# Recurrent loop of a graph network: ScalarE's bias input adds the two cell terms, GpSimd halves the state, and half B's gates are computed before half A's

**Trace summary.** The page is one execution under the profiler, slowest core; times in us unless marked ns, Lnnn a source line. Parts: engine busy times, 40 slices in busy tenths (PEclk is TensorE's granted clock), DMA queues, the critical chain, the costliest instruction groups (busy, mean ns, idle before and its releaser), DMA issues. The chain is left out here.

```text
span 3571.3 us, 122686 instructions
## 1 busy us (share of the span) xinstructions
PE 2845.4 (80%) x44164; PEld 2032.0 (57%) x44164; DVE 2064.7 (58%) x10857; ACT 1154.8 (32%) x5313; POOL 999.1 (28%) x1406
## 2 busy tenths in 40 slices
PE   8798677777777777777576697469997978997985
PEld 6555577777777777777433333245554644554653
DVE  4476666666666666666554544225654554654562
ACT  0133344444444444444222233101114631112651
POOL 0265000000000000000073000017863527882530
PEclk9899555555555555555598655786777986876997
DMA  0233000000000000000052000003321223331210
GB/s 11 85 103 91 1 0 0 0 0 0 0 0 0 0 0 0 0 0 0 18 161 80 18 0 12 23 28 88 91 77 37 61 62 90 92 91 29 60 42 8
DMA packets 121110, 130.09 MB, mean 36 GB/s; under 512 B 74403, under 2 KB 93015, under 8 KB 120551
## 3 DMA queue, kind: packets, MB, share of 16 engines
q0 software_dynamic: 87040, 87.83, 9.2%
q1 hardware_dynamic: 31714, 37.24, 3.5%
q10 hardware_dynamic: 2306, 4.41, 0.3%
HBM read 124.83 MB, written 3.84 MB: 36 GB/s over the span
## 5 line engine op out<-in xcount | busy, mean ns | idle before, releaser
L673 PE MATMUL lstm_ps_b<-lstm_h_hi,lstm_w_rec 128*128 128x1 f16 x7584 | 390.5, 167 | 285.8 <-DVE lstm_h_hi L774 285.8
L673 PEld LDWEIGHTS lstm_ps_b<-lstm_h_hi,lstm_w_rec 128*128 128x128 f16 x7584 | 300.2, 105 | 337.7 <-DVE lstm_h_hi L774 337.7
L819 POOL TENSOR_TENSOR l_h_all<-lstm_o_scaled,lstm_tanh_c 128x2 f32 x632 | 124.5, 197 | 1276.7 <-DVE lstm_h_hi L774 1276.7
L763 DVE SCALAR_TENSOR_TENSOR lstm_terms_a<-lstm_acted_a 128x4 f32<-128x4 f32 x632 | 103.3, 164 | 403.4 <-ACT lstm_acted_a L725 403.4
L673 PE MATMUL lstm_ps_a<-lstm_h_hi,lstm_w_rec 128*128 128x1 f16 x7584 | 334.4, 167 | 0.0
L725 ACT ACTIVATE lstm_acted_a<-lstm_ps_a 128x6 f32<-128x6 f32 x632 | 111.2, 176 | 653.6 <-PE lstm_ps_a L681 653.6
L673 PEld LDWEIGHTS lstm_ps_a<-lstm_h_hi,lstm_w_rec 128*128 128x128 f16 x7584 | 295.9, 105 | 0.0
L1698 POOL DMA_INDIRECT mess_rows<-table,mess_index x170 | 215.6, 1268 | 249.2 <-DVE mess_index L1786 233.8
L778 DVE SCALAR_TENSOR_TENSOR lstm_h_lo<-lstm_tanh_c,lstm_o_scaled,lstm_h_hi 128x1 f16<-128x1 f32 x1264 | 274.5, 217 | 0.0
L1409 POOL DMA_INDIRECT scores_left<-table,scores_index x170 | 210.8, 1240 | 190.6 <-DVE scores_index L1497 151.0
L1411 POOL DMA_INDIRECT scores_right<-table_r,scores_index x170 | 209.7, 1234 | 51.8 <-issue 37.8
(11 more groups left out here) (375 smaller groups left out, 8151.8 us busy)
## 6 DMA issues: line engine op xcount, KB each, us to landing
gin_attr<-edge_attr SPq DMA_DIRECT2D x85, 125.0 KB
sums_dst_row<-dst_row SPq DMA_DIRECT2D x17, 312.5 KB, 3.5
sums_prev_row<-prev_row SPq DMA_DIRECT2D x17, 312.5 KB, 4.4
scores_attr<-small_attr_t SPq DMA_DIRECT2D x170, 15.6 KB, 2.6
scores_left<-table,scores_index POOLq DMA_INDIRECT x170, 4.2
scores_right<-table_r,scores_index POOLq DMA_INDIRECT x170, 3.9
mess_rows<-table,mess_index POOLq DMA_INDIRECT x170, 4.1
sums_rows<-x_table,sums_index POOLq DMA_INDIRECT x85
```

Of the source, the lines that this page charges most:

```text
L673: ins = pe.matmul(out[:, at:at + 1], w_rec[:, k, part, m:m + P], h_hi[:, before, k:k + 1], start=False, stop=False, skip_group_check=True)
L763: return dve.scalar_tensor_tensor(out=terms[:], in0=acted[:, 0:2, :], scalar=1.0, in1=acted[:, 2:4, :], op0=ALU.add, op1=ALU.mult)
L819: pool.tensor_tensor(mem.h_all[:, :, bass.ds(t + u, 1)].rearrange("p k one -> p (k one)"), o_scaled[:, u, 0:3:2], tanh_c[:, u, 0:3:2], ALU ...
```

**Starting point.**

| what | value |
|---|---|
| time, median of 3 runs (lowest to highest) | 3563.41 us (3555.12 to 3571.49) |
| the profiled execution's own time | 3573.11 us |
| its span in the profile | 3571.3 us |
| mean granted TensorE clock, whole span | 0.68 of full speed |
| PE (matmul) busy | 2845.4 us, 80% of the span |
| PEld (weight load) busy | 2032.0 us, 57% |
| DVE (VectorE) busy | 2064.7 us, 58% |
| ACT (ScalarE) busy | 1154.8 us, 32% |
| POOL (GpSimd) busy | 999.1 us, 28% |

**Computes.**

```python
def lstm_unbatched(x, Wih, Whh, bih, bhh):
    xW = x @ Wih.T + (bih + bhh)
    def step(carry, xt):
        h, c = carry
        gates = xt + h @ Whh.T
        i, f, g, o = jnp.split(gates, 4)
        c = jax.nn.sigmoid(f) * c + jax.nn.sigmoid(i) * jnp.tanh(g)
        h = jax.nn.sigmoid(o) * jnp.tanh(c)
        return ((h, c), h)
    _, hs = jax.lax.scan(step, init, xW)
    return hs
agg = jax.ops.segment_sum(x[src], dst, num_segments=N_NODES)
h = jax.nn.relu(agg @ W_gcn.T + b_gcn)
z = lstm_unbatched(h, Wih_e, Whh_e, bih_e, bhh_e)     # 10 units
out = lstm_unbatched(z, Wih_d, Whh_d, bih_d, bhh_d)   # 256 units
```

**Modification.** The cell's tanh is no longer taken from a stored cell. ScalarE computes `tanh(0.5 * term0 + term1)` from the two terms, with the second term as the bias column of the activation; since a bias is one column, A and Z become two activations. VectorE still adds the cell, into `cells`, after the terms, and GpSimd multiplies it by 0.5 into the place where the next step's terms read it. TensorE's order is turned round: first all that needs only B's state (21 matmuls, for A's and B's gates and B's output gate), then, once A's state is there, the rest of B's gates and B's output gate (12), then the rest of A's and Z's (12), then A's output gate (7). ScalarE and VectorE handle B before A in the same way. TensorE now also waits for A's gates of the step before to have been read.

```diff
--- before.py
+++ after.py
@@ -46,8 +46,9 @@
 ONES = (96, 97)
 XE_HI = list(range(52, 92))
 XE_LO = list(range(98, P)) + list(range(20, 30))
-C_ONE = 80.0
+C_ONE = 40.0
 SATURATE = 60.0
+APART = 8
 
 
 VECS = ['L0_gnn_b_gcn', 'L1_gnn_b1', 'L1_gnn_b2', 'L1_gnn_bn1_gamma', 'L1_gnn_bn1_beta', 'L1_gnn_bn1_mean',
@@ -625,8 +626,9 @@
         z_in = ph.sb("z_in", [P, UL], F16)
         z_hi = ph.sb("z_hi", [P, 1], F16)
         h_hi, h_lo = ph.sb("h_hi", [P, 2, KF], F16), ph.sb("h_lo", [P, 2, KF], F16)
-        acted_a, acted_b = ph.sb("acted_a", [P, 4, 2]), ph.sb("acted_b", [P, 4, 1])
-        terms_a, terms_b = ph.sb("terms_a", [P, 2, 2]), ph.sb("terms_b", [P, 2, 1])
+        acted = ph.sb("acted", [P, 4, 3])
+        terms = ph.sb("terms", [P, 2, 3])
+        cells, halves = ph.sb("cells", [P, 3]), ph.sb("halves", [P, 3])
         acted_oa, acted_ob = ph.sb("acted_oa", [P, 2]), ph.sb("acted_ob", [P, 1])
         o_scaled, tanh_c = ph.sb("o_scaled", [P, UL, 3]), ph.sb("tanh_c", [P, UL, 3])
         ps_a, ps_b = ph.ps("ps_a", [P, 2, 512]), ph.ps("ps_b", [P, 2, 512])
@@ -635,7 +637,8 @@
         a_ready, oa_ready, b_ready, ob_ready = (ph.sem(n) for n in ("a_ready", "oa_ready", "b_ready", "ob_ready"))
         a_acted, oa_acted, b_acted, ob_acted = (ph.sem(n) for n in ("a_acted", "oa_acted", "b_acted", "ob_acted"))
         a_terms, b_terms, oa_scaled, ob_scaled = (ph.sem(n) for n in ("a_terms", "b_terms", "oa_scaled", "ob_scaled"))
-        a_cell, b_cell, a_tanh_c, b_tanh_c = (ph.sem(n) for n in ("a_cell", "b_cell", "a_tanh_c", "b_tanh_c"))
+        new_cells, halved = ph.sem("new_cells"), ph.sem("halved")
+        a_tanh_c, z_tanh_c, b_tanh_c = (ph.sem(n) for n in ("a_tanh_c", "z_tanh_c", "b_tanh_c"))
         a_hi, a_lo, b_hi, b_lo, z_split, z_ready = (ph.sem(n) for n in ("a_hi", "a_lo", "b_hi", "b_lo", "z_split", "z_ready"))
         h_kept = ph.sem("h_kept")
         block = ph.block()
@@ -683,32 +686,34 @@
                         return ins
 
                     O = (3,)
+                    pe.wait_ge(a_acted, t + u + 1)
+                    pe.wait_ge(b_hi, t + u + 1)
+                    by_hi(a, 0, 1)
+                    by_hi(b, 1, 1)
+                    pe.wait_ge(b_lo, t + u + 1)
+                    by_lo(b, 1, 1)
+                    by_lo(a, 0, 1)
+                    by_hi(ob, 1, 1, O)
+                    by_lo(ob, 1, 1, O)
                     pe.wait_ge(a_hi, t + u + 1)
                     by_hi(b, 1, 0)
+                    pe.wait_ge(a_lo, t + u + 1)
+                    by_lo(b, 1, 0).then_inc(b_ready, 1)
+                    by_hi(ob, 1, 0, O)
+                    by_lo(ob, 1, 0, O).then_inc(ob_ready, 1)
                     by_hi(a, 0, 0)
-                    pe.wait_ge(b_hi, t + u + 1)
-                    by_hi(a, 0, 1)
+                    by_lo(a, 0, 0)
                     pe.wait_ge(z_ready, t + u + 1)
                     for gate in range(3):
-                        pe.matmul(a[:, ZAT + gate * BL + s:ZAT + gate * BL + s + 1], w_in[:, 3 * gate + 2, :], z_in[:, u:u + 1],
-                                  start=False, stop=False, skip_group_check=True)
+                        last = pe.matmul(a[:, ZAT + gate * BL + s:ZAT + gate * BL + s + 1], w_in[:, 3 * gate + 2, :], z_in[:, u:u + 1],
+                                         start=False, stop=False, skip_group_check=True)
+                    last.then_inc(a_ready, 1)
                     pe.matmul(oa[:, ZAT + s:ZAT + s + 1], w_in[:, 11, :], z_in[:, u:u + 1],
                               start=False, stop=False, skip_group_check=True)
-                    pe.wait_ge(a_lo, t + u + 1)
-                    by_lo(a, 0, 0)
-                    pe.wait_ge(b_lo, t + u + 1)
-                    by_lo(a, 0, 1).then_inc(a_ready, 1)
-                    by_lo(b, 1, 1)
-                    by_lo(b, 1, 0)
-                    by_hi(b, 1, 1).then_inc(b_ready, 1)
-                    for k in range(KF):
+                    for k in (1, 0):
                         by_hi(oa, 0, k, O)
                         last = by_lo(oa, 0, k, O)
                     last.then_inc(oa_ready, 1)
-                    for k in range(KF):
-                        by_hi(ob, 1, k, O)
-                        last = by_lo(ob, 1, k, O)
-                    last.then_inc(ob_ready, 1)
                     if s == BL - 1:
                         from_inputs(1 - par, u - BL + 1, mem.xe_parts[:, bass.ds(t + (u + 1), BL)])
 
@@ -721,34 +726,35 @@
                     par, s = u // BL, u % BL
                     in_a = ps_a[:, par, 0:2 * ZAT].rearrange("p (c r) -> p c r", c=2)[:, :, 0:3 * BL].rearrange(
                         "p c (g s) -> p g c s", g=3)[:, :, :, s]
+                    act.wait_ge(b_ready, n)
+                    act.activation(acted[:, 0:3, 2], ps_b[:, par, 0:3 * BL].rearrange("p (g s) -> p g s", g=3)[:, :, s],
+                                   ACT.Tanh, scale=0.5 / G_SCALE).then_inc(b_acted, 1)
+                    act.wait_ge(ob_ready, n)
+                    act.activation(acted_ob[:], ps_ob[:, par, s:s + 1], ACT.Tanh, scale=0.5 / G_SCALE).then_inc(ob_acted, 1)
+                    act.wait_ge(b_terms, n)
+                    act.activation(tanh_c[:, u, 2:3], terms[:, 0, 2:3], ACT.Tanh, scale=0.5, bias=terms[:, 1, 2:3]).then_inc(b_tanh_c, 1)
                     act.wait_ge(a_ready, n)
-                    act.activation(acted_a[:, 0:3, :], in_a, ACT.Tanh, scale=0.5 / G_SCALE).then_inc(a_acted, 1)
-                    act.wait_ge(b_ready, n)
-                    act.activation(acted_b[:, 0:3, 0], ps_b[:, par, 0:3 * BL].rearrange("p (g s) -> p g s", g=3)[:, :, s],
-                                   ACT.Tanh, scale=0.5 / G_SCALE).then_inc(b_acted, 1)
+                    act.activation(acted[:, 0:3, AZ], in_a, ACT.Tanh, scale=0.5 / G_SCALE).then_inc(a_acted, 1)
                     act.wait_ge(oa_ready, n)
                     act.activation(acted_oa[:], ps_oa[:, par, 0:2 * ZAT].rearrange("p (c r) -> p c r", c=2)[:, :, s],
                                    ACT.Tanh, scale=0.5 / G_SCALE).then_inc(oa_acted, 1)
-                    act.wait_ge(a_cell, n)
-                    act.activation(tanh_c[:, u, AZ], acted_a[:, 3, :], ACT.Tanh, scale=0.5).then_inc(a_tanh_c, 1)
-                    act.wait_ge(ob_ready, n)
-                    act.activation(acted_ob[:], ps_ob[:, par, s:s + 1], ACT.Tanh, scale=0.5 / G_SCALE).then_inc(ob_acted, 1)
-                    act.wait_ge(b_cell, n)
-                    act.activation(tanh_c[:, u, BB], acted_b[:, 3, :], ACT.Tanh, scale=0.5).then_inc(b_tanh_c, 1)
+                    act.wait_ge(a_terms, n)
+                    act.activation(tanh_c[:, u, 0:1], terms[:, 0, 0:1], ACT.Tanh, scale=0.5, bias=terms[:, 1, 0:1]).then_inc(a_tanh_c, 1)
+                    act.activation(tanh_c[:, u, 1:2], terms[:, 0, 1:2], ACT.Tanh, scale=0.5, bias=terms[:, 1, 1:2]).then_inc(z_tanh_c, 1)
 
         @block.vector
         def _(dve):
             dve.memset(z_in[:], 0.0).then_inc(cleared, 1)
             dve.memset(h_hi[:], 0.0).then_inc(cleared, 1)
             dve.memset(h_lo[:], 0.0).then_inc(cleared, 1)
-            dve.memset(acted_b[:, 3, :], 0.0).then_inc(cleared, 1)
-            dve.memset(acted_a[:, 3, :], 0.0).then_inc(cleared, 1)
+            dve.memset(halves[:], 0.5).then_inc(cleared, 1)
+            dve.memset(acted[:, 3, :], 0.0).then_inc(cleared, 1)
             dve.memset(z_low[:], 0.0).then_inc(cleared, 1)
             dve.wait_ge(cleared, 6)
             dve.memset(z_low[32:32 + 2 * HE, :], 1.0).then_inc(cleared, 1)
-            dve.memset(acted_a[ONES[0]:ONES[1] + 1, 3, 1:2], C_ONE).then_inc(cleared, 1)
+            dve.memset(acted[ONES[0]:ONES[1] + 1, 3, 1:2], C_ONE).then_inc(cleared, 1)
             dve.wait_ge(cleared, 8)
-            for ready in (a_hi, a_lo, b_hi, b_lo, z_ready):
+            for ready in (a_hi, a_lo, b_hi, b_lo, z_ready, a_acted, halved):
                 dve.sem_inc(ready, 1)
             dve.sem_inc(h_kept, UL)
             with dve.Fori(0, STEPS // UL) as i:
@@ -758,14 +764,14 @@
                     even = u % 2
                     a, z, b = 0, 1, 2
 
-                    def terms_of(terms, acted):
-
-                        return dve.scalar_tensor_tensor(out=terms[:], in0=acted[:, 0:2, :], scalar=1.0,
-                                                        in1=acted[:, 2:4, :], op0=ALU.add, op1=ALU.mult)
-
-                    def cell_of(acted, terms):
-                        return dve.scalar_tensor_tensor(out=acted[:, 3, :], in0=terms[:, 1, :], scalar=0.5,
-                                                        in1=terms[:, 0, :], op0=ALU.mult, op1=ALU.add)
+                    def terms_of(cols):
+
+                        return dve.scalar_tensor_tensor(out=terms[:, :, cols], in0=acted[:, 0:2, cols], scalar=1.0,
+                                                        in1=acted[:, 2:4, cols], op0=ALU.add, op1=ALU.mult)
+
+                    def cell_of(cols):
```

(39 more changed lines are left out.)

**Effect.** Change in run time: +4.0%.

The changed kernel takes 3705.5 us in the median (3702.95 to 3710.49) against 3565.11 us: the ratio is 1.0398, 95% interval 1.0371 to 1.0426. It is slower by 140 us. The profiled execution has a span of 3701.8 us and a granted clock of 0.673 over the whole span.

A forecast was written before the change was run, and what follows sets the result against it. The prediction took a once-a-step chain in the recurrent loop as the bound: 0.64 plus 1.27 gives 1.91 us, plus 0.02 for unseen waits; 0.22 us gained times 632 steps, about 139 us, gives 3425 us, range 3375 to 3490.

The forecast's parts named there:

- A's gates to A's state: First part of one turn, through terms, cell and tanh: claimed to fall from 0.91 to 0.64 us a step.
- the wait of A's gates behind B's tanh in ScalarE: In the second part, A's state to the next gates: claimed to add about 0.12 us a step.
- The loop is bound by a chain, not by an engine's rate: Recurrent loop: a chain running round once a step sets the time, 2.15 us each before the change.
- 24 instead of 28 matmuls behind A's state, and 21 early ones under A's chain: Second part: fewer matmuls at 0.03 us each; with the queue and a 0.05 low-part wait, 1.24 becomes 1.27 us.
- 0.02 us for waits that can't be seen: Allowance added to the 1.91 us step for waits the forecaster could not see.
- GpSimd's halving has slack: GpSimd's multiplication by 0.5 was claimed to have slack, as was the extra Z activation; no time was charged.
- The strongest way to the other side: Both halves' chains serial, B's and Z's low parts late: 2.20 us a step, 3595 us; slower by over 0.5% given 0.06.

**Why the prediction was wrong.**

The forecast was 3425 us (3375 to 3490); the kernel took 3705.5 us, 140 us slower than before instead of about 139 us faster. It put a step at 1.93 us, and a step takes 2.38.

**The main cause of the slowdown, shown.** Two costs sit on the chain that goes round once a step, and the forecast had neither. They fell into two of its terms: A's gates to A's state, put at 0.64 us and measured at 0.86, and the wait of A's gates behind B's tanh in ScalarE, put at 0.12 us and measured at 0.29. Together these are 0.39 of the 0.45 us that each step takes longer than forecast.

1. *Pairs of waits, 132 us.* In the change the wait that comes last in time ahead of B's terms, B's state, A's state and the first matmul is the one that the trace shows on an instruction of its own (`EVENT_SEMAPHORE`, lines 791, 796, 807 and 690, 632 times each): each gap is 0.10 to 0.11 us instead of 0.03 to 0.06. With nothing but the two lines of each pair exchanged the kernel took 3573.27 us, 132 us less and within 0.2% of before. One such pair added to the kernel before, with a semaphore long reached, made it 34 us slower, 0.07 us for each step that gained it. So the price of such an instruction on VectorE, where its wait ends last, is about 0.07 us here: the gap of 0.10 to 0.11 less the 0.03 to 0.04 without it.
2. *The bias column, 119 us.* A tanh with a bias column takes 0.295 us instead of 0.204 and holds back the next activation 0.20 us from its start instead of 0.11. In the new order both count: B's tanh holds back A's gates, then A's tanh delays A's state. With the bias column taken off the three tanh (the second cell term left out) the kernel took 3586.83 us. So in these traces the column adds 0.091 us to a tanh, and the next activation starts 0.295 - 0.20 = 0.095 us before the tanh has ended.

With both taken away the kernel took 3453.36 us, 252 us less than the change. So the account is: order and the cell's sum off the chain 110 us faster, pairs of waits 132 us slower, bias column 119 us slower, sum 141 us slower. The 110 us are what is left in a kernel that leaves the second cell term out, so no run shows them for the whole computation.

**Point by point.**

- *The loop is bound by a chain, not by an engine's rate*: right. TensorE's busy time in 600 us fell from 473.82 to 448.87 us, at the same granted clock of 0.50, while the steps grew longer.
- *The cell's sum and an earlier scaling of the output gate take A's gates to state from 0.91 to 0.64 us*: the step that failed most. The sum did go, but the forecast took the tanh at 0.20 us, as in the kernel before, and the gap to the state at 0.04. Measured from A's gates at 1002.54 to A's state at 1003.40 it is 0.86 us: 0.27 to the terms, which wait behind B's delayed state, 0.19 to the tanh, 0.40 from the tanh's start to the state (0.30 of tanh, 0.10 of gap).
- *A's gates queue 0.12 us behind B's tanh in ScalarE*: the second step that failed; the mechanism right, the size wrong. The last matmul that A's gates need ends at 1002.22 by its modelled end, and the gates start at 1002.54, 0.32 later; before the change they started 0.03 after it, so the queue is worth 0.29 us. B's tanh itself holds them back 0.20 from its start, and it starts late because B's terms come 0.10 after B's gates. With A's gates taken ahead of B's tanh the kernel took 3586.84 us; then B's chain set the step.
- *24 instead of 28 matmuls behind A's state, and 21 early ones under A's chain*: right. TensorE runs the 21 from 1003.04 without a break until A's state is there, and from A's state to the end of A's last matmul it takes 1.12 us. But the step does not wait for that end: A's gates are held up by B's tanh. The forecast's sum here comes to 1.29 us and not to its 1.27 if each of the four matmuls saved is 0.03 us; 0.02 us a step is no part of the miss.
- *0.02 us for waits that can't be seen*: too small. In the changed kernel the shortest step takes 2.30 us and the mean is 2.38: a register instruction in six of eight steps adds 0.04, and the loop's turn, which 0.63 us of idle time on VectorE hid before, adds 0.04 (0.30 us once in eight steps). With both costs taken away a step takes 1.98 us on the mean; most steps take 1.93, as forecast, and the step with the loop's turn 2.30. Its parts are then near the forecast's as well: 1.27 us from A's state to A's gates, and 0.66 instead of 0.64 from there to the state.
- *GpSimd's halving has slack*: right; after A's state at 1003.40 it ends at 1003.90, and the next step's B terms, which read it, start at 1004.44.
- *The strongest way to the other side*, B's low part and Z's low part arriving last, was not what happened: the halves' chains are indeed strung together, but at ScalarE, and the loss is in the gaps and in the longer tanh. VectorE stands idle 0.17 us ahead of A's state, waiting for A's tanh and not behind B's low part.

Taken alone in the old order, the tanh from the terms is no gain either: 3636.77 us, 73 us slower than before. The output gate's tanh stands ahead of it in ScalarE, so it starts only 0.05 us sooner, and then takes 0.08 longer; and Z's tanh, now an activation of its own, goes ahead of B's, so that B's state comes 0.50 us after A's instead of 0.40, and A's next gates 0.10 later. The price of the cell's sum as a row shows it, 0.20 us, was never to be had there.

What stays open: how the 110 us are shared between the order and the cell's sum, and what the exchanged waits and A's gates first would give together; neither was run.

**What to carry to other kernels.**

In a loop whose step is a chain of short instructions, price the hand-overs, not only the instructions: each gap from an end to the start that it releases is part of the chain, and two kernels with the same instructions differed by 132 us of 3573 by the order in which two wait lines were written. Give the instruction on the chain a single wait, or, as here, write the wait that ends last first and the one that is long done behind it. A form of instruction that the kernel before does not have (here the bias column) has no row there, so its price has to be measured before a saving of the same size is counted on it.

**What the runs showed that was not expected.**

- A split wait costs about 0.07 us at its place in VectorE even when the other semaphore was reached before the loop, and nothing that the trace shows when the long-reached one is the split one (gaps of 0.03 and 0.04 with the waits exchanged). The kernel before paid it too, in the fifth of its eight steps, where A's terms also wait for stored states.
- The loop's turn leaves VectorE idle 0.53 us. Before, 0.63 us of idle time in every step hid it; with 0.23 us left it costs 0.30 us a turn, and with 0.15 us left (waits exchanged and no bias column) 0.37.
- The two edits' gains added almost exactly, 132 and 119 us alone and 252 together, as fits two costs on one chain. B's chain is near, as the run with A's gates first showed; that both edits shorten it too is read from the rows and was not tested by itself.
